# The diagonal scores of a gated linear attention as two products of rounded operands instead of one float32 product

## The chip, the cores and the metric

The kernel runs on one core of one Trainium2 chip. The time is the device time of one execution in microseconds (us); the number to predict is the median of several executions of the changed kernel. Shorter is better. The engines are called as the profile calls them: PE (matrix products, with PEld for its weight loads), DVE (vector), ACT (scalar), POOL (GpSimd), SP (which only issues transfers).

## The reference, cut to what matters

Two layers run after each other on x of shape (8, 512, 256). The first is a gated linear attention over 8 sequences of 512 tokens, the second routes each of the 4096 tokens to one of 8 expert networks.

```python
q = silu(x @ wq); k = sigmoid(x @ wk); v = x @ wv; f = 1.0 - k      # 2 heads of 128 channels
# theta is a cumulative sum of +pi or -pi per token, so cos(theta) is +1 or -1 and sin(theta) is 0
def step(S, inp):                                                   # for each token t
    S = S * exp(g)[..., None] + kt[..., None] * vt[..., None, :]    # g = log f, per channel
    return S, einsum('bhk,bhkv->bhv', qt * scale, S)
out = gla_scan(...) * sigmoid(x @ wg1 @ wg2)
x = x + (layernorm(out) * norm_w) @ wo
x = x + moe(layernorm(x))       # per token: 256 -> 1024 -> 256 by its expert, mixed with the token
```

Token t's output holds the score of the token with itself, the sum over the 128 channels of q times k, and the scores with earlier tokens. The change is about the first of these, the diagonal of the score matrix.

## The kernel before, in words

Every engine has a queue of its own, in an order written out by hand; engines meet at semaphores (`need(engine, semaphore, ...)` waits, `.then_inc` signals). There is no scheduler. Most tensors are slices of one SBUF tensor, `arena`, and the profile shows them all by that name.

The attention phase takes the first 320 us. It is a pipeline over the sequences with nine steps, 0 to 8, each some 36 us. In one step, `step(a, b, c, nxt)`, three sequences are in hand at once: sequence a is projected (q, k, v, gate) and its diagonal is made, sequence b goes through seven "levels" of the decayed scores and its output product, sequence c is normalised, projected by wo, added to x, and its rows are scattered by expert. Step 0 has only a, step 1 has a and b, steps 2 to 7 have all three, step 8 has b and c. `nxt` is the sequence whose x is being normalised for the next step; step 7 has none. In the trace of before step 0 runs from about 10.8 us, step 1 from 32.6, step 4 from 138.0 to 174.5, step 7 from 249.0, step 8 from 286.2 to 322.

What happens to sequence a near the diagonal, by engine:

- POOL multiplies the decays pairwise into a tree of seven sizes (L657, seven instructions), multiplies q by k into `qk` (L662, 128x1024), computes scale and shift for the next x (`norm`, L595 to L601), and multiplies q by the decays (L676, 128x1024, signalled as `s_q0`).
- ACT copies the two halves of v out of PSUM (`v_copy`, L732), takes the sigmoid of the two halves of the gate (`gate_sigmoid`, L833), copies c's transposed rows between them (`x1_copies`), then normalises the next x (`x_norm`, four L759), copies the keys for level 0 (`mix`, four 128x128 L732), writes c's rows (`rows_of`, eight instructions, L849 and L852) and, in the next step, copies the transposed x (`xn_copy`), which PE's first projection there (`k_proj`, L990) reads.
- PE makes the diagonal with one float32 product per head, `diagonal` (L1035): a 128x128 matrix of ones times 512 columns of `qk`, so that every row holds the sum over channels. The profile lists a float32 product as two records. It waits for the gate's sigmoid of its half, since that empties the bank. After the first comes half of b's outputs (L1070, L1071, with c's affinities, L1111), after the second the other half.
- DVE keeps the diagonal of that by a product with the identity (`attn_diagonal`, L1345), between b's gating (L1530) and c's affinities; PE's next `transposes` and the levels wait for it. In step 0 DVE then casts the masks (L1605) ahead of the first level update (L1328). In step 7 it first builds the tables of the expert tiles (`early_tables`, L1406 to L1441, 19 small instructions).

The last phase, from 322 us, runs the expert network tile by tile. Its second half (L1245 to L1250) already uses products of rounded operands of the type fp32r: a high part and a low part, with one record per product.

Of the kernel before, what the change touches and what calls it, by code (L numbers as in the profile page):

```python
# [47 lines left out]
P = 128  # L48
# [32 lines left out]
def build_program(nc, x, wq, wk, wv, wo, wg1, wg2, norm_w, centroids_t, ln_g, ln_b, w1_t, b1, w2_t, b2, out):  # L81
# [31 lines left out]
    with ctx:  # L113
# [35 lines left out]
        qk = lay.take(H * T)  # L149
# [26 lines left out]
        x1_t = lay.take(DC * T)  # L176
# [44 lines left out]
        ones = sb("ones", [P, P], F32)  # L221
        masks = sb("masks", [P, LEVELS * NCH * HALF], U8)
# [78 lines left out]
        s_q0 = sem("q0_ready")  # L301
        s_dz = sem("diag_summed")
# [239 lines left out]
        def _(pool):  # L542
# [91 lines left out]
            def step(a, b, c, nxt):  # L634
# [13 lines left out]
                if a is not None:  # L648
                    dec = decay[a.par]

                    need(pool, s_f0, H, a, H)
                    need(pool, s_state, 5, before(a, 2), 5)
                    for l in range(1, LEVELS + 1):
                        if l > 1:
                            need(pool, s_tree, LEVELS, a, l - 1)
                        two = tree(dec, l - 1).rearrange("p (n two) -> p n two", two=2)
                        pool.tensor_tensor(tree(dec, l), two[:, :, 0], two[:, :, 1], ALU.mult).then_inc(s_tree, 1)  # L657

                    need(pool, s_q, H, a, H)
# [14 lines left out]
                if a is not None:  # L674
                    need(pool, s_o, 2, before(a, 2), 2)
                    pool.tensor_tensor(queries(kq[a.par]), q_raw.rearrange("p (m s) -> p m s", s=2 * P),  # L676
                                       tree(dec, 0).rearrange("p (m s) -> p m s", s=2 * P), ALU.mult).then_inc(s_q0, 1)
# [47 lines left out]
        def _(act):  # L725
            start_at_one(act, [s_wide, s_mix, s_xn, s_f, s_on, s_xnt, s_k, s_qs, s_g1, s_v, s_gate, s_kt, s_ont, s_x1t, s_alpha, s_zn, s_base, s_xl, s_hr])
# [73 lines left out]
            def o_copy(c, i):  # L800
                need(act, s_ot, DC, c, i + 1)
                if i == 0:
                    need(act, s_y, 2, c, 0)
                copy(o_t[:, i * T:(i + 1) * T], bank_c[i][:, :]).then_inc(s_ont, 1)
# [24 lines left out]
            def gate_sigmoid(a, i):  # L829
# [3 lines left out]
                act.activation(gate[a.par][:, i * 512:(i + 1) * 512], bank_a[1 - i][:, :], ACT.Sigmoid).then_inc(s_gate, 1)  # L833

# [20 lines left out]
            def step(a, b, c, nxt):  # L855
# [35 lines left out]
                of(a, v_copy, 0)  # L891
                of(a, v_copy, 1)
                of(a, gate_sigmoid, 0)
# [3 lines left out]
                of(nxt, x_norm)  # L897
                of(a, mix, 0, 0)
                of(a, mix, 0, 1)
                of(c, rows_of)  # L900
# [38 lines left out]
            x_norm(Step(0, 0, 2))  # L939
            pipeline(act, step)  # L940
# [25 lines left out]
        def _(pe):  # L966
# [297 lines left out]
            pe.wait_ge(s_const, 1)  # L1264
            pe.wait_ge(s_wqk, 32)
# [32 lines left out]
        def _(dve):  # L1298
            start_at_one(dve, [*s_stat.values(), *s_mom.values(), s_f0, s_q, s_up, s_pick, s_state, s_og,
# [30 lines left out]
            def pick(b, l):  # L1330
# [4 lines left out]
                for odd in range(2):  # L1335
# [3 lines left out]
                    dve.copy_predicated(picked(attn_t[b.par], l, odd), mask, scores.rearrange("p m (n h) -> p m n h", h=2 ** l)).then_inc(s_pick, 1)  # L1339

# [166 lines left out]
            def states(b):  # L1507

                need(dve, s_kv, 2, b, 1)
                f7 = tree(decay[b.par], LEVELS)  # L1510
# [22 lines left out]
            def step(a, b, c, nxt):  # L1533
# [61 lines left out]
                of(nxt, x_stats)  # L1595
                if nxt is None:
                    early_tables()
# [143 lines left out]
```

## Time and profile before

| what | us |
|---|---|
| median of 3 executions | 609.88 (609.61 to 614.47) |
| the profiled execution's own time | 613.98 |
| its span, from the first to the last instruction | 612.2 |

The rows further down are of the profiled execution. A row of a timeline or of the chain reads: start in us from the span's start, length in us, engine and line, output<-inputs, shapes, xcount for several merged, and in brackets how long the engine stood idle before it and who ended that. Lengths of matmul records contain a tail in which the next one already runs; the chain's pieces don't.

### The profile page before, as it was taken

To read this page: it belongs to the slowest core of one execution; us is meant where nothing else is said; L and a number is where in the kernel's file an instruction comes from. 1 tells how busy PE (TensorE), PEld (TensorE's weight loads), DVE (VectorE), ACT (ScalarE), POOL (GpSimd) and SP (SyncE) were. 2 spreads that over 40 slices of the span, in tenths; PEclk is the share of its full clock that TensorE was granted. 3 is DMA by queue.
4 is the path that set the end of the run, shared out by engine and by line. 5 is a ranking of instruction groups with operands and counts; after the bars stand their busy time and mean duration, and the time that the engine had idled before them with its cause. 6 is when DMAs were issued, how large, how long until landed. Compare 5 with 4: busy or idle time off the path is not lost.

```text
span 612.2 us, 12947 instructions
## 1 busy us (share of the span) xinstructions
PE 568.2 (93%) x3854; PEld 490.3 (80%) x3854; DVE 432.9 (71%) x990; ACT 341.8 (56%) x754; POOL 313.1 (51%) x390
## 2 busy tenths in 40 slices
PE   2988999999999999999779999999999999999991
PEld 1556778687777867777669998999999999999990
DVE  1396895969779597898672445435888888888880
ACT  3464758768586775856564342224565565565550
POOL 7715244564725548253613425335767767767721
PEclk9999999999999999999699999999999999999996
DMA  8920111121112011020469447556765665665400
GB/s 300 417 94 0 35 36 35 70 70 60 46 35 76 30 69 36 13 92 2 124 213 347 168 160 256 190 190 208 231 217 193 225 228 190 239 224 195 142 6 0
DMA packets 25188, 83.61 MB, mean 137 GB/s; under 512 B 3821, under 2 KB 13423, under 8 KB 18992
## 3 DMA queue, kind: packets, MB, share of 16 engines
q1 hardware_dynamic: 16896, 59.57, 27.6%
q0 software_dynamic: 7552, 22.89, 11.4%
q8 instruction: 24, 0.39, 0.3%
q10 hardware_dynamic: 688, 0.52, 0.3%
q14 instruction: 28, 0.23, 0.1%
HBM read 70.35 MB, written 13.53 MB: 137 GB/s over the span
## 4 chain that ended last, share of the span: by engine, by line
PE 81%; DVE 8%; issue 4%; POOL 3%; DMA 2%; ACT 1%; DVEq 0%; ACTq 0%; POOLq 0%
PE bank_a L1215 21%; PE bank_a L990 8%; PE bank_l L978 7%; PE bank_l L1231 6%; PE bank_l L1250 4%; PE bank_l L1245 4%; PE bank_l L1246 4%; PE bank_c L1094 4%; PE bank_a L1019 4%; DVE arena L1328 3%; PE bank_b L1071 3%; PE bank_a L1035 2%; PE bank_a L1028 2%; PE bank_b L1070 2%; PE bank_c L1111 2%
## 5 line engine op out<-in xcount | busy, mean ns | idle before, releaser
L1215 PE MATMUL bank_a<-masks,arena 128*128 128x128 f32 x1248 | 145.9, 275 | 0.0
L1215 PEld LDWEIGHTS bank_a<-masks,arena 128*128 128x128 f32 x1248 | 143.4, 192 | 0.5
L1328 DVE TENSOR_TENSOR arena<-arena 128x256 f32<-128x256 f32 x224 | 92.1, 456 | 12.4 <-PE bank_l L978 11.0
L978 PEld LDWEIGHTS bank_l<-arena,k_mix 128*128 128x128 f32 x448 | 65.2, 197 | 43.7 <-ACT k_mix L732 27.4
L1627 DVE TENSOR_TENSOR arena<-bank_a,b_col 128x512 f32<-128x512 f32 x78 | 53.9, 691 | 63.9 <-PE bank_a L1215 52.7
L683 POOL DMA_INDIRECT arena<-rows_by_expert,take_idx x39 | 47.7, 1223 | 81.7 <-DVE k_mix L1641 79.3
L978 PE MATMUL bank_l<-arena,k_mix 128*128 128x128 f32 x448 | 72.9, 288 | 10.6 <-DVE arena L1339 7.3
L990 PE MATMUL bank_a<-arena 128*128 128x512 f32 x160 | 82.0, 611 | 0.0
L732 ACT ACTIVATE k_mix<-arena 128x128 f32<-128x128 f32 x224 | 60.4, 308 | 35.7 <-DVE arena L1328 30.7
L911 ACT ACTIVATE masks<-bank_b,b_col,g_col 128x128 f32<-128x128 f32 x78 | 31.4, 454 | 60.4 <-PE bank_b L1203 60.4
L1647 DVE TENSOR_TENSOR w_low<-w_sb,w_high 128x2048 fp32r<-128x2048 f32 x27 | 61.9, 2293 | 3.7 <-issue 2.8
L689 POOL TENSOR_SCALAR put_of<-arena,skip 128x1 int32<-128x1 f32 x39 | 61.7, 1583 | 1.0
L921 ACT ACTIVATE h_high<-arena 128x512 fp32r<-128x512 f32 x54 | 31.1, 623 | 53.8 <-PE bank_l L1250 51.2
L657 POOL TENSOR_TENSOR arena<-arena 128x512 f32<-128x512 f32 (+6 forms) x56 | 27.5, 490 | 59.4 <-DVE arena L1489 55.6
L695 POOL DMA_INDIRECT out<-k_mix,put_of x39 | 41.4, 1063 | 24.2 <-DVE k_mix L1641 13.5
L1245 PE MATMUL bank_l<-w_high,h_high 128*128 128x256 f32 x216 | 53.0, 288 | 0.8 <-ACT h_high L921 0.8
L732 ACT ACTIVATE w_high<-w_sb 128x2048 fp32r x27 | 51.2, 1895 | 0.0
L1246 PE MATMUL bank_l<-w_low,h_high 128*128 128x256 f32 x216 | 50.6, 277 | 0.0
L1231 PE MATMUL bank_l<-w_sb,arena 128*128 x192 | 43.7, 381 | 1.3 <-issue 1.3
L732 ACT ACTIVATE arena<-bank_a 128x512 f32<-128x512 f32 x40 | 23.8, 594 | 34.5 <-PE bank_a L1019 28.5
L631 POOL DMA_INDIRECT rows_by_expert<-arena x32 | 33.5, 1048 | 16.6 <-issue 16.6
L1245 PEld LDWEIGHTS bank_l<-w_high,h_high 128*128 128x128 f32 x216 | 40.6, 188 | 1.0 <-issue 1.0
(160 smaller groups left out, 1079.4 us busy)
## 6 DMA issues: line engine op xcount, KB each, us to landing
arena<-w SPq DMA_DIRECT2D x39, 1024.0 KB
arena<-x SPq DMA_DIRECT2D x16, 512.0 KB, 3.5
w_sb<-w SPq DMA_DIRECT2D x8, 1024.0 KB, 14.8
arena<-b SPq DMA_DIRECT2D x1, 1024.0 KB
arena<-rows_by_expert,take_idx POOLq DMA_INDIRECT x39
out<-k_mix,put_of POOLq DMA_INDIRECT x39
rows_by_expert<-arena POOLq DMA_INDIRECT x32
arena<-wk SPq DMA_DIRECT2D x1, 256.0 KB, 4.0
```

What stands on the lines that cost most here:

```text
L683: pool.indirect_dma_start(out=gathered[p].bitcast(I32), out_offset=None, in_=rows, in_offset=bass.IndirectOffsetOnAxis(ap=take_idx[:, n:n ...
L689: pool.tensor_scalar(put_of[:, n:n + 1], gathered[p][:, 2 * D + 1:2 * D + 2], skip[:, n:n + 1], None, ALU.add).then_inc(s_put, 1)
L732: return act.activation(dst, src, ACT.Copy)
L978: ins = pe.matmul(bank, k_mix[l % 2][:, m * P:(m + 1) * P], level_queries(buf, m, l), start=True, stop=True)
L990: return pe.matmul(bank[:, :], w[:, i * width + h * P:i * width + (h + 1) * P], xn_t[:, i * T:(i + 1) * T], start=(i == 0), stop=(i == DC ...
L1215: m = pe.matmul(bank_a[k // 4][:, k % 4 * P:(k % 4 + 1) * P], w1_now[t.par][:, i * F + k * P:i * F + (k + 1) * P], xl_t[t.par % 2][:, i * ...
L1231: m = pe.matmul(bank_l[p][:, 0:D], h_act[:, k * P:(k + 1) * P], w2_sb[:, bass.ds(e * (FC * D) + k * D, D)], start=(k == 0), stop=(k == FC ...
L1245: pe.matmul(bank_l[p][:, 0:D], h_high[:, h], w2_high[p][:, w], start=(k == 0), stop=False)
L1246: pe.matmul(bank_l[p][:, 0:D], h_high[:, h], w2_low[p][:, w], start=False, stop=False)
L1328: dve.tensor_tensor(half, half, factor(decay[b.par], h, l, second), ALU.mult).then_inc(s_up, 1)
L1627: dve.tensor_tensor(h_sb[:, n * 512:(n + 1) * 512].rearrange("p (k t) -> p k t", t=P), bank_a[n][:, :].rearrange("p (k t) -> p k t", t=P), ...
L1647: dve.tensor_tensor(w2_low[t.par % 2], w2_of(e), w2_high[t.par % 2], ALU.subtract).then_inc(s_wlo, 1)
```

## The change

Per head, `diagonal` becomes two products of fp32r operands added up in the same bank: ones times `qk_high`, which is `qk` rounded by an ACT copy, and ones times `qk_low`, which is `qk` minus `qk_high`, by a DVE subtraction. That is two more ACT copies and two more DVE subtractions of 128x512 per step, for 8 steps, and a rounded copy of the ones, once, for which PE waits at the start. `qk_low` is written in place of `qk`; `qk_high` takes the room of `x1_t`, which now shares that of `o_t`.

```diff
-        qk = lay.take(H * T)
+        qk_low = lay.take_rounded("qk_low", H * T)
+        qk = arena[:, lay.at - H * T:lay.at]
...
-        x1_t = lay.take(DC * T)
+        x1_t = o_t
+        qk_high = lay.take_rounded("qk_high", H * T)
...
+            def qk_high_part(a, h):
+                need(act, s_qk, 1, a, 1)
+                need(act, s_dz, H, a, 0)
+                copy(qk_high[:, h * T:(h + 1) * T], qk[:, h * T:(h + 1) * T]).then_inc(s_qkhi, 1)
...
             x_norm(Step(0, 0, 2))
+            act.wait_ge(s_const, 1)
+            copy(ones_r[:, :], ones[:, :]).then_inc(s_ones, 1)
             pipeline(act, step)
...
-                need(pe, s_qk, 1, a, 1)
+                need(pe, s_qkhi, H, a, h + 1)
+                need(pe, s_qklo, H, a, h + 1)
                 need(pe, s_gate, 2, a, h + 1)
-                pe.matmul(bank_a[1 - h][:, :], ones[:, :], qk[:, h * T:(h + 1) * T], start=True, stop=True).then_inc(s_dz, 1)
+                pe.matmul(bank_a[1 - h][:, :], ones_r[:, :], qk_high[:, h * T:(h + 1) * T], start=True, stop=False)
+                pe.matmul(bank_a[1 - h][:, :], ones_r[:, :], qk_low[:, h * T:(h + 1) * T], start=False, stop=True).then_inc(s_dz, 1)
...
             pe.wait_ge(s_const, 1)
+            pe.wait_ge(s_ones, 1)
...
+            def qk_low_part(a, h):
+                need(dve, s_qkhi, H, a, h + 1)
+                w = slice(h * T, (h + 1) * T)
+                dve.tensor_tensor(qk_low[:, w], qk[:, w], qk_high[:, w], ALU.subtract).then_inc(s_qklo, 1)
...
                 of(nxt, x_stats)
+                for h in range(H):
+                    of(a, qk_low_part, h)
                 if nxt is None:
                     early_tables()
```

Two waits come with it whose signals are long there: ACT's first copy into `o_t` for c's affinity product of the sequence before, and DVE's `states` for the tree.

On POOL the order changes in step 0 alone. Names are `arena` throughout: the product q times k is the 128x1024, the decays' tree the rows of falling size, and the product of q with the decays the 128x4x256. Before:

```order
28 L585 AFFINE_SELECT arena<-arena 128x64 x28
29 L657 TENSOR_TENSOR arena<-arena 128x512
30 L657 TENSOR_TENSOR arena<-arena 128x256
31 L657 TENSOR_TENSOR arena<-arena 128x128
32 L657 TENSOR_TENSOR arena<-arena 128x64
33 L657 TENSOR_TENSOR arena<-arena 128x32
34 L657 TENSOR_TENSOR arena<-arena 128x16
35 L657 TENSOR_TENSOR arena<-arena 128x8
36 L662 TENSOR_TENSOR arena<-arena 128x1024
37 L595 TENSOR_SCALAR x_neg_mean<-x_mom 128x4
```

And POOL in step 0 now:

```order
28 L591 AFFINE_SELECT arena<-arena 128x64 x28
29 L671 TENSOR_TENSOR arena<-arena 128x1024
30 L601 TENSOR_SCALAR x_neg_mean<-x_mom 128x4
31 L602 TENSOR_SCALAR x_vareps<-x_mom 128x4
32 L604 TENSOR_TENSOR x_rstd<-x_vareps,minus_half 128x4
33 L607 TENSOR_TENSOR x_shift<-x_neg_mean,x_rstd 128x4
34 L686 TENSOR_TENSOR arena<-arena 128x4x256
35 L662 TENSOR_TENSOR arena<-arena 128x512
36 L662 TENSOR_TENSOR arena<-arena 128x256
```

The tree went from ahead of the product q times k to behind the product with the decays. On ACT in step 0 the place after g1 and the two halves of v (the 128x512 x3 out of bank_a), before:

```order
14 L732 ACTIVATE arena<-bank_a 128x512 x3
15 L833 ACTIVATE arena<-bank_a 128x512 x2
16 L759 ACTIVATE arena<-arena,x_shift,x_rstd 128x256 x4
17 L732 ACTIVATE k_mix<-arena 128x128 x4
18 L732 ACTIVATE arena<-bank_a 128x512
```

And ACT in step 0 now:

```order
15 L744 ACTIVATE arena<-bank_a 128x512 x3
16 L744 ACTIVATE qk_high<-arena 128x512 x2
17 L846 ACTIVATE arena<-bank_a 128x512 x2
18 L744 ACTIVATE k_mix<-arena 128x128 x4
19 L771 ACTIVATE arena<-arena,x_shift,x_rstd 128x256 x4
```

Both rounding copies stand behind the v copies there, and the keys of level 0 ahead of the next x. In the steps 1 to 7 the first rounding copy stands between the two v copies, the second behind them, and the rest is as before. On DVE in step 7, the place where the states (L1519, now L1556) are followed by the tables (L1406, now L1442), now:

```order
303 L1548 COPY arena<-bank_b 128x256
304 L1556 SCALAR_TENSOR_TENSOR arena<-arena,bank_b 128x128 x4
305 L1375 TENSOR_TENSOR qk_low<-arena,qk_high 128x512 x2
306 L1442 TENSOR_TENSOR arena<-arena 128x8
307 L1443 TENSOR_SCALAR arena<-arena 128x8
```

The two subtractions stand ahead of the whole of the tables; before, row L1406 followed L1519 directly.

## Rows read from the trace of the kernel before

**Rows 1.** page, part 1: busy us, share, instructions

```profile
PE 568.2 (93%) x3854; PEld 490.3 (80%) x3854; DVE 432.9 (71%) x990; ACT 341.8 (56%) x754; POOL 313.1 (51%) x390
```

**Rows 2.** middle and last step: length, each engine busy, granted clock

```profile
138.00:174.50 36.50, 36.30 (x213) 28.15 (x213) 29.18 (x87) 26.38 (x72) 19.09 (x28) 1.00 0.17 59
286.20:322.00 35.80, 25.97 (x165) 22.88 (x163) 26.17 (x86) 18.70 (x53) 12.81 (x20) 0.86 0.47 151
```

**Rows 3.** chain that ended last, middle step: start us, us, what

```profile
167.14 0.86 PE bank_a L1028 x4
168.00 0.86 PE bank_a L1035 x2
...
171.89 0.96 PE bank_a L1035 x2
```

**Rows 4.** PE, middle step: start us, us, instruction [idle before]

```profile
176.96 1.10 PE L990 MATMUL bank_a<-arena 128*128 128x512 f32 x2
```

**Rows 5.** chain in the last phase: eight 128x256 products of rounded operands

```profile
508.34 0.96 PE bank_l L1250 x8
```

**Rows 6.** timeline of ACT, the same middle step

```profile
165.44 0.60 ACT L732 ACTIVATE arena<-bank_a 128x512 f32<-128x512 f32 x1 [1.07 <-PE bank_a L1019]
166.36 0.60 ACT L833 ACTIVATE arena<-bank_a 128x512 f32<-128x512 f32 x1 [0.33 <-PE bank_a L1028]
...
168.04 0.60 ACT L833 ACTIVATE arena<-bank_a 128x512 f32<-128x512 f32 x1
...
175.56 0.60 ACT L732 ACTIVATE arena<-bank_a 128x512 f32<-128x512 f32 x1
```

**Rows 7.** groups by line, first 330 us: busy us, mean ns

```profile
L732 ACT ACTIVATE k_mix<-arena 128x128 f32<-128x128 f32 x224 | 60.4, 308 | 35.7 <-DVE arena L1328 30.7 <-PE bank_l L978 2.6 <-issue 2.1
...
L1489 DVE SCALAR_TENSOR_TENSOR arena<-arena 128x512 f32<-128x512 f32 x16 | 11.0, 685 | 7.2 <-ACT arena L786 7.2
...
L786 ACT ACTIVATE arena<-arena 128x512 f32<-128x512 f32 x16 | 10.0, 626 | 0.0
```

**Rows 8.** two-SBUF-input lines of DVE: ns min/median/max

```profile
L1328 DVE TENSOR_TENSOR arena<-arena x224: 399/419/1264, 34.2 to 308.6; 128x256 f32<-128x256 f32 x112
...
L1426 DVE TENSOR_TENSOR arena<-arena,iota_p x2: 160/1120/2080, 278.0 to 375.4; 128x1 f32<-128x1 f32 x2
```

**Rows 9.** timeline of POOL, step 0

```profile
22.13 3.48 POOL L657 TENSOR_TENSOR arena<-arena 128x512 f32<-128x512 f32 x7 [3.78 <-DVE arena L1489]
25.57 2.35 POOL L662 TENSOR_TENSOR arena<-arena 128x1024 f32<-128x1024 f32 x1
...
29.91 2.36 POOL L676 TENSOR_TENSOR arena<-arena 128x1024 f32<-128x1024 f32 x1
```

**Rows 10.** timeline of step 0: PE, ACT and DVE

```profile
10.80 1.94 PE L985 MATMUL bank_a<-ident,arena 128*128 128x128 f32 x8 [10.80 <-ACT arena L759]
...
27.04 0.60 ACT L732 ACTIVATE arena<-bank_a 128x512 f32<-128x512 f32 x1 [1.13 <-PE bank_a L1019]
...
30.80 0.69 DVE L1345 TENSOR_TENSOR arena<-bank_a,ident 128x512 f32<-128x512 f32 x1 [0.33 <-PE bank_a L1035]
31.40 2.75 DVE L1605 CAST masks<-arena 128x3584 uint8<-128x3584 f32 x1
```

**Rows 11.** timeline of step 7: DVE, ACT and POOL

```profile
275.33 0.16 DVE L1406 TENSOR_TENSOR arena<-arena 128x8 f32<-128x8 f32 x1
...
277.16 0.60 ACT L732 ACTIVATE arena<-bank_a 128x512 f32<-128x512 f32 x1 [1.07 <-PE bank_a L1019]
...
277.75 2.36 POOL L676 TENSOR_TENSOR arena<-arena 128x1024 f32<-128x1024 f32 x1
...
281.85 0.69 DVE L1345 TENSOR_TENSOR arena<-bank_a,ident 128x512 f32<-128x512 f32 x1
...
283.40 0.69 DVE L1530 SCALAR_TENSOR_TENSOR arena<-bank_b,arena 128x512 f32<-128x512 f32 x1 [0.86 <-PE bank_b L1071]
...
286.39 0.69 DVE L1530 SCALAR_TENSOR_TENSOR arena<-bank_b,arena 128x512 f32<-128x512 f32 x1 [0.60 <-PE bank_b L1071]
```

More of the change, by code:

```diff
@@ L221, in build_program @@
         ones = sb("ones", [P, P], F32)
+        ones_r = sb("ones_rounded", [P, P], F32R)
         masks = sb("masks", [P, LEVELS * NCH * HALF], U8)
@@ L301, in build_program @@
         s_q0 = sem("q0_ready")
+        s_qkhi = sem("qk_high_ready")
+        s_qklo = sem("qk_low_ready")
+        s_ones = sem("ones_rounded")
         s_dz = sem("diag_summed")
@@ L647, in step, with decay_tree @@
                         gather(n)
-                if a is not None:
+                def decay_tree():
                     dec = decay[a.par]
@@ L657, in step @@
                         pool.tensor_tensor(tree(dec, l), two[:, :, 0], two[:, :, 1], ALU.mult).then_inc(s_tree, 1)
+                if a is not None:
+                    if b is not None:
+                        decay_tree()
                     need(pool, s_q, H, a, H)
@@ L675, in step @@
                     need(pool, s_o, 2, before(a, 2), 2)
+                    need(pool, s_f0, H, a, H)
                     pool.tensor_tensor(queries(kq[a.par]), q_raw.rearrange("p (m s) -> p m s", s=2 * P),
-                                       tree(dec, 0).rearrange("p (m s) -> p m s", s=2 * P), ALU.mult).then_inc(s_q0, 1)
+                                       tree(decay[a.par], 0).rearrange("p (m s) -> p m s", s=2 * P), ALU.mult).then_inc(s_q0, 1)
+                    if b is None:
+                        decay_tree()
             def gather(n):
@@ L725, in _ @@
         def _(act):
[L726 removed]
+            start_at_one(act, [s_wide, s_qkhi, s_mix, s_xn, s_f, s_on, s_xnt, s_k, s_qs, s_g1, s_v, s_gate, s_kt, s_ont, s_x1t, s_alpha, s_zn, s_base, s_xl, s_hr])
             act.dma_start(wg1_sb.rearrange("p (c n) -> p c n", c=DC), wg1.rearrange("(c p) n -> p c n", p=P)).then_inc(s_wvg, 16)
@@ L803, in o_copy @@
                     need(act, s_y, 2, c, 0)
+                    need(act, s_affz, 1, c, 0)
                 copy(o_t[:, i * T:(i + 1) * T], bank_c[i][:, :]).then_inc(s_ont, 1)
@@ L891, in step @@
                 of(a, v_copy, 0)
+                if b is not None:
+                    of(a, qk_high_part, 0)
                 of(a, v_copy, 1)
+                if b is None:
+                    of(a, qk_high_part, 0)
+                of(a, qk_high_part, 1)
                 of(a, gate_sigmoid, 0)
@@ L895, in step @@
                 of(a, gate_sigmoid, 1)
-                of(nxt, x_norm)
+                if b is not None:
+                    of(nxt, x_norm)
                 of(a, mix, 0, 0)
                 of(a, mix, 0, 1)
+                if b is None:
+                    of(nxt, x_norm)
                 of(c, rows_of)
@@ L1298, in _ @@
         def _(dve):
-            start_at_one(dve, [*s_stat.values(), *s_mom.values(), s_f0, s_q, s_up, s_pick, s_state, s_og,
+            start_at_one(dve, [*s_stat.values(), *s_mom.values(), s_qklo, s_f0, s_q, s_up, s_pick, s_state, s_og,
                                s_x1, s_at0, s_aff, s_best, s_route, s_slot, s_hb, s_yb, s_yo])
@@ L1509, in states @@
                 need(dve, s_kv, 2, b, 1)
+                need(dve, s_tree, LEVELS, b, LEVELS)
                 f7 = tree(decay[b.par], LEVELS)
```

## The prediction

> **What bounds the kernel now.** First the page: PE is busy 93% of the span [rows 1], but that is a mean, so the table of stretches comes next. In a middle step PE is busy 36.3 of 36.5 us and DVE 29.2; in the last step of the attention phase PE is busy only 26.0 of 35.8 us, at a granted clock of 0.86 [rows 2]. So in the middle steps every piece taken from PE is worth its full length until another engine comes too late, and in the last step PE is no bound: it follows the levels, which go round between DVE, ACT and PE and begin when DVE is free. Third, the chain that ended last runs through both diagonal products of a middle step, with 0.86 and 0.96 us [rows 3]. There the change hits the bound. Then I looked for whoever arrives second, on the timelines of ACT, DVE and POOL.
>
> **PE's saving.** Before, a step pays 0.86 + 0.96 = 1.82 us for its two diagonals. A product of rounded operands with 256 columns takes 0.96 / 8 = 0.12 us in the last phase [rows 5]. With 512 columns I take 0.22 to 0.24; four of them are 0.9 us. PE saves 0.9 us per step, over eight steps 7.4 us. That is the ceiling, and I go through the steps for what stands against it.
>
> **Steps 2 to 6: the added work fits, but ACT caps the gain.** ACT's first rounding copy goes into the 1.07 us of idle ahead of the second v copy. The second follows that copy: an ACT copy of this size is a record of 0.63 us from SBUF [rows 7], and the next begins some 0.5 us after its start. v copy at 165.44, rounding copy at 165.94, gate sigmoid at 166.46 instead of 166.36, where 0.33 us of idle had been [rows 6]. c's copies slip by 0.1 us, and the second gate sigmoid is free at 168.04 as before, because it waits for PE's gate product, which ends at 168.00 [rows 3, 6]. From there ACT works without a gap until it copies the transposed x at 175.56, done at 176.16 [rows 6]. This block hangs on the gate product, which is ahead of the diagonals, so it doesn't move when they shrink. PE begins the projection that reads this copy at 176.96 [rows 4]; shortened by 0.94 it would be ready at 176.02, and finds its input at about 176.2. The gain is 0.75 us, not 0.94. DVE has two subtractions to add, priced by the nearest instruction of their size with both inputs in SBUF, 0.69 us [rows 7]. DVE stands idle there for 3.6 us, so they are hidden, but POOL's small instructions for the next x may be held up by them for some tenths, and ACT's block with them. I take **0.7 us per step, 3.5 us for five**; bounds 0.4 and 0.94.
>
> **Step 1** has no sequence c, so ACT's block lacks the eight row instructions and comes early. The whole **0.94 us** stays.
>
> **What the subtraction collides with.** The trace has two DVE lines of this kind, two inputs in SBUF. L1328 takes 0.42 us, but 1.26 once; L1426, one element per partition, takes 0.16 us in one place and 2.08 in the other [rows 8]. That long one began at 278.05 and ended at 280.13, and POOL's product L676 ran from 277.75 to 280.11 [rows 11]. So such an instruction of DVE waits until a long POOL product over SBUF is over. The subtraction is of the same kind, and I hold it to the same wait. The Trainium skill states this as a rule (SBUF — State Buffer, section "SBUF: two separate sides"): a DVE instruction with two SBUF inputs and a GpSimd instruction that reads SBUF exclude each other for the whole instruction. By that rule the writing of a rounded type makes no difference, and the forecast stands; without it the first rival below does.
>
> **Step 0: later by 2.2 us.** PE now waits for the copy of the ones, 128x128, 0.31 us by the nearest row [rows 7]; PE had started 0.15 us behind ACT's last piece [rows 10], so everything moves back by about 0.2 us. Without the tree ahead of it, POOL's product q times k runs when q is there, 23.4 to 25.8 us instead of 25.57 to 27.92 [rows 9]; the next x's norm takes 1.9 us (from 28.0 to the 29.91 of the row), and L676 runs from 27.8 to 30.15 instead of 29.91 to 32.27. ACT's second v copy starts at 27.04 + 0.2 [rows 10], the first rounding copy ends at 28.4. So the first subtraction is issued at 28.4 into the middle of L676, and waits until 30.15: done at 30.7. Now POOL is at the tree, whose first instruction takes about 1.0 of the 3.48 us [rows 9], and it stands ahead of the second subtraction: done at 32.3. The diagonals, at 28.7 and 29.7 before, come at 30.8 and 32.35; the second masking of DVE begins at 33.0 instead of 30.80, and the cast of the masks, 2.75 us, at 33.6 instead of 31.40 [rows 10]. The level updates of step 1 stand behind that cast, ACT's copies and PE's products behind them, so +2.2 us go into step 1. Bounds: if the second subtraction gets in ahead of the tree it is +1.3; if POOL goes first both times it is +2.9.
>
> **Step 7: later by 2.1 us.** There is no next x, and DVE goes from the states to the tables at 275.33; it is busy with them until the first masking at 281.85 [rows 11], 6.5 us, of which 1.9 are the wait in L1426. Now the subtractions stand ahead. The first is over by 277.4. The second needs ACT's copy behind the v copy of 277.16, ready at 278.3; L676 has the port from 277.75 to 280.11, so it ends at 280.85. The tables follow, 6.5 - 1.9 = 4.6 us, until 285.45: the masking is late by 3.6 us. DVE had 0.86 and 0.60 us of idle ahead of its two gatings [rows 11], which absorb 1.46. The rest, **2.1 us**, delays the first update of step 8, whose levels begin on DVE; PE's 0.94 us are lost in its wait. Bounds: +1.4 (below) and +3.
>
> **The sum.** +2.2 (step 0) - 0.94 (step 1) - 3.5 (steps 2 to 6) + 2.1 (step 7) = -0.1 us. The last phase keeps its code and its shapes and moves as a whole. On the profiled execution, 613.98 us, this gives 613.9; that one lies 4.1 us above the median of 609.88, which I take as the level. **Forecast 609.7 us: no change.** A measurement of this kernel can tell about 1% (6.1 us) from none.
>
> **Rivals.**
>
> 1. *The subtraction runs beside POOL.* For it: no row shows an instruction with this output type beside a long POOL product. Then the subtractions of step 0 are done at 29.6 us, and step 0 costs nothing. In step 7 the second is done at 279.0, but the tables' own first two-input instruction still waits until 280.1; the masking is late by 2.9, less 1.46: +1.4. Sum: -0.94 - 3.7 + 1.4 = -3.2, **606.7 us**.
> 2. *The full gain*, with ACT early enough and no wait anywhere: -7.4, **602.5 us**. Against it: ACT's gapless block [rows 6] and the tables' length.
> 3. *PE's clock falls in step 1: slower.* In the last step PE, idle for a quarter of the time, ran at the lower of its two levels (1.2 instead of 2.4 GHz) for a share of 0.28 of 35.8 us, 10 us [rows 2]. In the new step 0, PE waits 1.6, 0.9 and, ahead of the first level 1 product, 1.7 us within 8 us. It decides at this point: if that is enough for the clock to fall as it fell there, some 10 us of step 1 run at half speed, half of them hidden behind DVE's levels, and it costs 4 to 5 us: **614 us**. Against it: before, PE idled 1.5 us at the same place and the clock stayed at 1.0. With a longer fall in step 8 too, it reaches 616.
> 4. *The gain is not made*: two rounded products of 512 columns cost as much as the float32 one (it would take 0.45 us each, twice what [rows 5] scale to). Then the two delays alone remain, less what steps keep: +4.3, **614.2 us**.
>
> **Chances.** Forecast 0.52; rival 1 0.24; rival 2 0.04; rival 3 0.15; rival 4 0.05. From these: faster by over 1% 0.06 (rival 2 and the far end of 1), slower by over 1% 0.06 (rival 3 with both falls, rival 4 with the upper bounds), within 1% 0.88. The range reaches from the good end of rival 1, 605.5, to rival 3, 614. The bounds of the forecast itself lie inside: step 0 +1.3 to +2.9, steps 2 to 6 -4.7 to -2.0, step 7 +1.4 to +3.0 give 606.9 to 612.8.
>
> **What the new profile would show.** Right: the four diagonal records of a middle step take 0.9 us on the chain; the subtraction is 0.7 us in steps 1 to 6 but 1.5 us or more in step 0 and step 7, ending just behind POOL's L676; step 1's first level update begins near 36.4 us instead of 34.2; DVE reaches the first masking of step 7 some 3.6 us later within its step; the period of a middle step is 35.8 us instead of 36.5. Wrong: subtractions of one length everywhere (rival 1), a period of 35.6 and an early step 8 (rival 2), a granted clock below 1 in the stretch 32 to 66 us (rival 3). What I don't foresee would be a stall of PE in the middle steps, where a subtraction or rounding copy comes later than the gate's sigmoid.

## The result, and the profile after

The changed kernel takes **608.14 us** (median of 10 executions, 607.55 to 613.42). The kernel before, measured beside it, takes 611.39 us (10 executions, 609.09 to 614.88). The ratio is 0.9951 with a 95% interval of 0.9929 to 0.9974. In a second comparison (run e1) it is 0.9972, 0.9952 to 0.9993, although the two medians differ there by only 0.1 us. So the ratios show a small gain, 0.3 to 0.5%, which is inside the "no change" of 1%. The time is inside the range of the forecast (605.5 to 614), but 1.6 us under the forecast of 609.7.

The profiled execution of the changed kernel has a span of 608.4 us, that of before 612.2. First the busy times, to be held against [rows 1]:

```profile
PE 564.7 (93%) x3854; PEld 494.6 (81%) x3854; DVE 447.3 (74%) x1006; ACT 348.3 (57%) x771; POOL 318.0 (52%) x390
```

Then the table of stretches for a middle step and the last step, against [rows 2]; the columns are length, busy time of PE, PEld, DVE, ACT and POOL, granted clock, share and GB/s of the DMA:

```profile
137.40:173.10 35.70, 35.50 (x213) 28.07 (x212) 30.98 (x90) 27.22 (x74) 19.31 (x28) 1.00 0.18 59
284.98:320.00 35.02, 27.93 (x174) 25.72 (x175) 25.06 (x83) 19.75 (x55) 14.62 (x24) 0.81 0.56 184
```

In the middle step PE is busy 35.50 of 35.70 us: it still bounds, and the step is shorter by what PE lost. DVE carries 1.8 us more, ACT 0.8, both hidden. The last step has a granted clock of 0.81 instead of 0.86.

The chain that ended last, in the same middle step, against [rows 3]:

```profile
167.63 0.23 PE bank_a L1064
167.86 0.24 PE bank_a L1065
...
171.12 0.33 PE bank_a L1064
171.46 0.23 PE bank_a L1065
```

The four pieces add up to 1.03 us, where the two float32 products had 1.82. ACT and PE around them, the timeline, against [rows 4] and [rows 6]:

```profile
163.40 0.60 ACT L744 ACTIVATE arena<-bank_a 128x512 f32<-128x512 f32 x1 [2.69 <-PE bank_a L1047]
163.89 0.62 ACT L744 ACTIVATE qk_high<-arena 128x512 fp32r<-128x512 f32 x1
165.06 0.60 ACT L744 ACTIVATE arena<-bank_a 128x512 f32<-128x512 f32 x1 [0.55 <-PE bank_a L1047]
165.56 0.62 ACT L744 ACTIVATE qk_high<-arena 128x512 fp32r<-128x512 f32 x1
166.08 0.59 ACT L846 ACTIVATE arena<-bank_a 128x512 f32<-128x512 f32 x1
...
175.10 0.57 ACT L744 ACTIVATE arena<-bank_a 128x512 f32<-128x512 f32 x1
```

```profile
175.80 1.10 PE L1018 MATMUL bank_a<-arena 128*128 128x512 f32 x2
```

The rounding copies sit where the prediction put them. ACT's copy of the transposed x is done at 175.67, and PE takes it up at 175.80 without having waited: by the start of the record 0.13 us of room are left; run e3 finds 0.2.

Now the two steps that were to cost something. POOL and DVE in step 0, against [rows 9] and [rows 10]:

```profile
27.04 2.36 POOL L686 TENSOR_TENSOR arena<-arena 128x1024 f32<-128x1024 f32 x1
29.35 6.09 POOL L662 TENSOR_TENSOR arena<-arena 128x512 f32<-128x512 f32 x7
```

```profile
27.63 3.77 DVE L1375 TENSOR_TENSOR qk_low<-arena,qk_high 128x512 fp32r<-128x512 f32 x2 [3.38 <-ACT qk_high L744]
31.32 0.68 DVE L1381 TENSOR_TENSOR arena<-bank_a,ident 128x512 f32<-128x512 f32 x1
32.23 0.69 DVE L1381 TENSOR_TENSOR arena<-bank_a,ident 128x512 f32<-128x512 f32 x1 [0.24 <-PE bank_a L1065]
32.84 2.08 DVE L1644 CAST masks<-arena 128x3584 uint8<-128x3584 f32 x1
34.95 0.77 DVE L1359 TENSOR_TENSOR arena<-arena 128x256 f32<-128x256 f32 x2
```

The two subtractions take 3.77 us together, against 2 x 0.69 undisturbed; the first ends behind POOL's L686, and POOL's tree needs 6.09 us instead of 3.48, as the second subtraction and the cast fall into it. But the cast takes 2.08 us, not 2.75, and step 1's first update comes at 34.95, not 36.4.

DVE in step 7, against [rows 11], with POOL's product:

```profile
271.90 0.69 DVE L1375 TENSOR_TENSOR qk_low<-arena,qk_high 128x512 fp32r<-128x512 f32 x1 [1.19 <-ACT qk_high L744]
273.57 2.33 DVE L1375 TENSOR_TENSOR qk_low<-arena,qk_high 128x512 fp32r<-128x512 f32 x1 [0.98 <-ACT qk_high L744]
275.82 0.15 DVE L1442 TENSOR_TENSOR arena<-arena 128x8 f32<-128x8 f32 x1
...
280.41 0.69 DVE L1381 TENSOR_TENSOR arena<-bank_a,ident 128x512 f32<-128x512 f32 x1
...
284.98 1.41 DVE L1359 TENSOR_TENSOR arena<-arena 128x256 f32<-128x256 f32 x4
```

```profile
272.98 2.37 POOL L686 TENSOR_TENSOR arena<-arena 128x1024 f32<-128x1024 f32 x1
```

The second subtraction waits out L686 and takes 2.33 us. The tables follow without the wait they had before.

To compare steps I use three kinds of marks in each trace: DVE's second product of q in step 0 (q2; L1494 before, L1530 now), its copy ahead of the states (L1511 before, L1548 now; m1 to m8 in steps 1 to 8), and the first level update of step 1 (u1) and of step 8 (u8). These are q2, u1, m7 and u8 in the trace of before:

```profile
22.47 0.69 DVE L1494 TENSOR_TENSOR arena<-bank_a,arena 128x512 f32<-128x512 f32 x1 [0.43 <-ACT arena L794]
...
34.19 1.43 DVE L1328 TENSOR_TENSOR arena<-arena 128x256 f32<-128x256 f32 x4
...
273.74 0.39 DVE L1511 COPY arena<-bank_b 128x256 f32<-128x256 f32 x1
...
288.07 1.41 DVE L1328 TENSOR_TENSOR arena<-arena 128x256 f32<-128x256 f32 x4
```

and q2 and m7 in that of after, whose u1 (34.95) and u8 (284.98) stand above:

```profile
21.91 0.69 DVE L1530 TENSOR_TENSOR arena<-bank_a,arena 128x512 f32<-128x512 f32 x1 [0.43 <-ACT arena L806]
...
269.00 0.42 DVE L1548 COPY arena<-bank_b 128x256 f32<-128x256 f32 x1
```

The table holds differences of their start times. "Before, again" is a second profiled execution of the kernel before (run e8).

| us | before | before, again | after | after, again (e1) |
|---|---|---|---|---|
| q2 to u1 (rest of step 0) | 11.72 | 11.72 | 13.04 | 13.02 |
| u1 to m1 | 21.00 | 23.12 | 22.08 | 21.00 |
| m1 to m2 (step 1) | 33.91 | 33.91 | 33.28 | 33.27 |
| m2 to m3, m3 to m4 | 36.48, 36.43 | 36.48, 36.47 | 35.67, 35.67 | 35.72, 35.70 |
| m4 to m5, m5 to m6 | 37.30, 37.38 | 36.47, 36.47 | 35.69, 35.70 | 35.70, 35.70 |
| m6 to m7 | 37.04 | 36.74 | 35.96 | 35.94 |
| m7 to u8 (rest of step 7) | 14.33 | 14.33 | 15.98 | 15.98 |
| u8 to m8 | 23.93 | 21.93 | 22.79 | 22.25 |

Two things in it differ between two executions of one kernel, and the second trace of before was needed to see them. First, the trace on which the prediction was made has periods of 37.3 us in steps 4 and 5. There DVE stood idle although PE's product was done; once this was

```profile
188.06 0.76 DVE L1328 TENSOR_TENSOR arena<-arena 128x256 f32<-128x256 f32 x2 [0.98 <-PE bank_l L978]
```

In the second trace of before these waits are absent, and all its periods are 36.47 us up to step 6. Secondly, u1 to m1 depends on whether PE's granted clock fell in step 1. The stretch from 32 to 57 us in the four traces, in the order before, before again, after, after again:

```profile
32.00:57.00 25.00, 21.57 (x110) 14.45 (x111) 21.54 (x49) 14.63 (x46) 6.16 (x9) 1.00 0.15 45
```

```profile
32.00:57.00 25.00, 22.87 (x104) 15.64 (x103) 19.93 (x46) 13.74 (x41) 5.80 (x8) 0.86 0.13 43
```

```profile
32.00:57.00 25.00, 22.87 (x105) 15.76 (x104) 20.93 (x44) 13.77 (x41) 8.38 (x13) 0.86 0.14 43
```

```profile
32.00:57.00 25.00, 21.60 (x112) 14.18 (x111) 21.43 (x48) 13.74 (x41) 8.89 (x13) 1.00 0.13 43
```

Each kernel has one trace at a granted clock of 1.00 (the number behind POOL's) and one at 0.86.

### The profile page after: what moved, and what is told of

It is laid out like the page before. It is cut to its first block, busy times and chain, and to the rows that moved or that the text cites. A ratio compares the mean times of both kernels' runs of the same rounds, so it can differ in the third digit from the quotient of the medians.

```text
span 608.4 us, 13011 instructions
## 1 busy us (share of the span) xinstructions
PE 564.7 (93%) x3854; PEld 494.6 (81%) x3854; DVE 447.3 (74%) x1006; ACT 348.3 (57%) x771; POOL 318.0 (52%) x390
## 4 chain that ended last, share of the span: by engine, by line
PE 84%; DVE 7%; issue 3%; DMA 2%; POOL 1%; ACT 1%; DVEq 0%; ACTq 0%; POOLq 0%
PE bank_a L1245 21%; PE bank_a L1018 11%; PE bank_l L1006 8%; PE bank_l L1261 6%; PE bank_c L1124 5%; PE bank_a L1047 5%; PE bank_l L1280 4%; PE bank_l L1275 4%; PE bank_l L1276 4%; PE bank_b L1101 2%; PE bank_b L1100 2%; PE bank_a L1056 2%; PE bank_b L1086 2%; PE bank_c L1141 2%; PE bank_b L1233 1%
## 5 line engine op out<-in xcount | busy, mean ns | idle before, releaser
L1359 DVE TENSOR_TENSOR arena<-arena 128x256 f32<-128x256 f32 x224 | 94.5, 468 | 8.2 <-PE bank_l L1006 8.1
L1006 PEld LDWEIGHTS bank_l<-arena,k_mix 128*128 128x128 f32 x448 | 68.0, 204 | 36.7 <-ACT k_mix L744 24.6
L1006 PE MATMUL bank_l<-arena,k_mix 128*128 128x128 f32 x448 | 74.4, 294 | 5.9 <-DVE arena L1370 4.6
L637 POOL DMA_INDIRECT rows_by_expert<-arena x32 | 33.6, 1049 | 16.9 <-issue 16.9
```

Source lines behind the costliest of these rows:

```text
L1006: ins = pe.matmul(bank, k_mix[l % 2][:, m * P:(m + 1) * P], level_queries(buf, m, l), start=True, stop=True)
L1359: dve.tensor_tensor(half, half, factor(decay[b.par], h, l, second), ALU.mult).then_inc(s_up, 1)
```

## The experiments

Eleven kernels ran. Those named together shared a chip: e1 to e4, e5 to e8, e9 to e11. All ratios are to the kernel before on that chip. The diffs are against the changed kernel, except for e9.

**e1, the changed kernel again.** No edit.

> The changed kernel once more, so that the next three have it on their own chip and its clock pattern is seen a second time. Expected: 608 us, 3 us under the kernel before; period of a middle step 35.7 us. Theory A (the fall of PE's clock in step 0 comes from the waits that the change put there): the granted clock falls again near 33 us. Theory B (chance of one execution): it doesn't.

Measured: 609.17 us against 609.27, ratio 0.9972 (0.9952 to 0.9993); periods of 35.70 us; the clock stayed at 1.00 in step 1. So B on the clock. The ratio gives a gain nearer to 0.3% here, the medians give 0.1 us instead of the 3 us that were expected. The executions of this kernel stand in two groups, five from 607.33 to 607.87 and seven from 609.16 to 609.45, so a median can lie in either.

**e2, the float32 product with all the added work.**

```diff
-                pe.matmul(bank_a[1 - h][:, :], ones_r[:, :], qk_high[:, h * T:(h + 1) * T], start=True, stop=False)
-                pe.matmul(bank_a[1 - h][:, :], ones_r[:, :], qk_low[:, h * T:(h + 1) * T], start=False, stop=True).then_inc(s_dz, 1)
+                pe.matmul(bank_a[1 - h][:, :], ones[:, :], qk_plain[:, h * T:(h + 1) * T], start=True, stop=True).then_inc(s_dz, 1)
```

`qk_plain` is `qk_high` read as float32.

> All the added work stays (rounding copies, subtractions, their waits, the orders of step 0), but each diagonal is again one float32 product, of the ones by the rounded high part; the low part is subtracted and waited for, but left out of the sum. Theory A (the gain per step is PE's own, 1.80 us of records against 1.03): 0.77 us come back in each of steps 1 to 6, period 36.45 us, and nothing in step 7, where PE waits anyway: 612.5 to 613 us. Theory B (most of the gain of steps 4 to 6 and 8 was a stall of DVE of 1 us each that the kernel before had): if the stall hangs on the float32 product it comes back too, periods of 37.3 us in the late steps, 615 to 616 us; if it hangs on something else that the change moved, the periods stay at 36.45.

Measured: 613.91 us, ratio 1.0081 (1.006 to 1.0102), 4.7 us above e1. DVE's copy ahead of the states, m4 and m5 on its timeline:

```profile
163.42 0.42 DVE L1548 COPY arena<-bank_b 128x256 f32<-128x256 f32 x1
```

```profile
199.89 0.42 DVE L1548 COPY arena<-bank_b 128x256 f32<-128x256 f32 x1
```

They are 36.47 us apart, the undisturbed period of before. 36.47 - 35.70 = 0.77 us per step is what the rounded products bring; six steps make 4.6 us, about the 4.7 of the times. Theory A holds. The stalls are not tied to the float32 product: none here. With all the added work and no saving the kernel is 0.8% slower than before, 4.6 us. Its marks against those of before, again, show 4.0 us of that: 1.65 from q2 to u1, 0.16 in step 1, 1.64 from m7 to u8 and 0.5 in step 8; steps 2 to 6 pay nothing (36.47 in both).

**e3, the high part alone.**

```diff
-                need(pe, s_qklo, H, a, h + 1)
...
-                pe.matmul(bank_a[1 - h][:, :], ones_r[:, :], qk_high[:, h * T:(h + 1) * T], start=True, stop=False)
-                pe.matmul(bank_a[1 - h][:, :], ones_r[:, :], qk_low[:, h * T:(h + 1) * T], start=False, stop=True).then_inc(s_dz, 1)
+                pe.matmul(bank_a[1 - h][:, :], ones_r[:, :], qk_high[:, h * T:(h + 1) * T], start=True, stop=True).then_inc(s_dz, 1)
...
-                for h in range(H):
-                    of(a, qk_low_part, h)
```

> Only the high part: one rounded product per head; the low product, the subtractions and the waits for them are left out, so the diagonal is that of the rounded q times k. The rounding copies stay, so ACT's work is that of the changed kernel. Theory A (ACT's gapless block caps the saving of a middle step; PE comes 0.13 us behind the copy of the transposed x now): period 35.55 us. Theory B (no cap): another 0.48 us per step, period 35.2 us. Both: without the subtractions, first update of step 1 at 34.2 instead of 34.95 us, and step 7's tables start with the states, but run into POOL's long product, first update of step 8 some 2 us earlier within the step. Sum: A 604.5 us, B 602.4 us.

Measured: 604.13 us, ratio 0.9922 (0.9897 to 0.9947), period 35.50 us. PE sheds another 0.47 us of records per step, but the period falls by 0.2. The rest is here, PE ahead of its first projection:

```profile
173.04 1.13 PE L1018 MATMUL bank_a<-arena 128*128 128x512 f32 x2 [0.24 <-ACT arena L744]
```

with ACT's copy at

```profile
172.41 0.58 ACT L744 ACTIVATE arena<-bank_a 128x512 f32<-128x512 f32 x1
```

So ACT's block does cap a middle step, at 36.47 - 35.50 = 0.97 us under before. q2 to u1 is 10.60 us, m7 to u8 13.07: without subtractions both are even shorter than before.

**e4, the orders of step 0 undone.**

```diff
                 if a is not None:
-                    if b is not None:
-                        decay_tree()
+                    decay_tree()
...
-                if b is not None:
-                    of(a, qk_high_part, 0)
+                of(a, qk_high_part, 0)
                 of(a, v_copy, 1)
...
-                if b is not None:
-                    of(nxt, x_norm)
+                of(nxt, x_norm)
                 of(a, mix, 0, 0)
                 of(a, mix, 0, 1)
```

> The change with the orders of step 0 undone: POOL's decay tree ahead of q times k again, ACT's first rounding copy between the v copies and the next x ahead of the keys, as in the other steps. Worked out from the rows: q times k is done at 27.9 us, the first rounding copy holds up the second v copy until 28.5 us and with it gate, diagonals and maskings; the cast ends near 35.1 instead of 34.9 us. So theory A (the new order hardly matters): 608.1 to 608.5 us. Theory B (the subtractions then miss POOL's long product and the tree, and PE's clock stays up): 1 us less, 607. Theory C (the new order is what keeps step 0 cheap): 1.5 to 2.5 us more, 610.

Measured: 607.91 us, ratio 0.9976 (0.9952 to 1.0); eleven of the twelve executions took 606.99 to 610.47 us, one 1173.33, which I can't explain; without it the median is 607.87. By time it is nearest to theory A, but the median is below both A's band and e1's 609.17, so the times don't show a gain of the new order. By mechanism there is something of B and C: both subtractions now take 0.69 us,

```profile
28.09 0.69 DVE L1366 TENSOR_TENSOR qk_low<-arena,qk_high 128x512 fp32r<-128x512 f32 x1 [3.81 <-ACT qk_high L741]
29.10 0.69 DVE L1366 TENSOR_TENSOR qk_low<-arena,qk_high 128x512 fp32r<-128x512 f32 x1 [0.31 <-ACT qk_high L741]
```

and u1 comes 12.26 us behind q2 instead of 13.04; but PE then waits 1.33 us for ACT's keys, which stand behind the next x again, and q2 to m1 is 35.59 us against 35.12 of the changed kernel in a trace with the same falls of the clock. By these two traces the new order is worth half a microsecond.

**e5, POOL's product early in step 7.** Its four lines become the function `q0_product`.

```diff
+                if a is not None and nxt is None:
+                    q0_product()
                 if c is not None:
                     need(pool, s_zn, TJ, c, 0)
...
                 if a is not None:
-                    need(pool, s_o, 2, before(a, 2), 2)
-                    need(pool, s_f0, H, a, H)
-                    pool.tensor_tensor(queries(kq[a.par]), q_raw.rearrange("p (m s) -> p m s", s=2 * P),
-                                       tree(decay[a.par], 0).rearrange("p (m s) -> p m s", s=2 * P), ALU.mult).then_inc(s_q0, 1)
+                    if nxt is not None:
+                        q0_product()
```

> The changed kernel, but in step 7 POOL's product of q with the decays stands ahead of the scale and shift for sequence c instead of behind them. It then runs from 269.9 to 272.3 us and the second subtraction, which waited 1.64 us for it, finds the port free. Theory A (that wait is the cost of step 7): first update of step 8 1.5 us earlier within its step, 606.6 us. Theory B (the wait is absorbed, or the first subtraction and the norm take its place): no change, 608.1 us.

Measured: 608.31 us, ratio 0.9963 (0.9937 to 0.9989). DVE and then POOL in step 7:

```profile
271.78 0.85 DVE L1381 TENSOR_TENSOR qk_low<-arena,qk_high 128x512 fp32r<-128x512 f32 x1 [1.19 <-ACT qk_high L750]
273.45 0.69 DVE L1381 TENSOR_TENSOR qk_low<-arena,qk_high 128x512 fp32r<-128x512 f32 x1 [0.82 <-ACT qk_high L750]
```

```profile
269.73 2.36 POOL L675 TENSOR_TENSOR arena<-arena 128x1024 f32<-128x1024 f32 x1
```

With POOL's product out of the way the second subtraction takes 0.69 us, and m7 to u8 falls from 15.98 to 14.39. That is theory A in the trace, 1.6 us. The time, 608.31, is that of theory B; it can't be told from e1 on another chip, with executions again in two groups, 606.46 to 607.51 and 609.11 to 610.01, and one at 613.06.

**e6, the cast of the masks early in step 0.**

```diff
                 of(nxt, x_stats)
+                if b is None:
+                    dve.wait_ge(s_mask, 1)
+                    dve.tensor_copy(masks[:, :].rearrange("p (l m s) -> p l m s", m=PAIRS, s=HALF),
+                                    mask_f.rearrange("p (l s) -> p l s", s=HALF).unsqueeze(2).broadcast_to([P, 2 * LEVELS, PAIRS, HALF])).then_inc(s_mask, 1)
                 for h in range(H):
                     of(a, qk_low_part, h)
+                if b is None:
+                    dve.wait_ge(s_mask, 2)
...
                 of(c, route)
-                if b is None:
-                    dve.wait_ge(s_mask, 1)
...
-                    dve.wait_ge(s_mask, 2)
```

> The changed kernel, but in step 0 the cast of the masks (2.08 us) stands ahead of the two subtractions, in the 3.38 us in which DVE waits for the first rounding copy, instead of behind the second masking. Theory A (DVE alone sets the first level update of step 1): it comes at 32.9 instead of 34.95 us, and the whole is 2 us faster, 606.1 us. Theory B (PE's level products or POOL's late tree come next): 0.5 us or less.

Measured: 606.3 us, ratio 0.9925 (0.9896 to 0.9954). DVE in step 0, then POOL:

```profile
23.87 2.77 DVE L1636 CAST masks<-arena 128x3584 uint8<-128x3584 f32 x1
27.34 1.29 DVE L1375 TENSOR_TENSOR qk_low<-arena,qk_high 128x512 fp32r<-128x512 f32 x2 [0.70 <-ACT qk_high L744]
...
31.85 1.22 DVE L1359 TENSOR_TENSOR arena<-arena 128x256 f32<-128x256 f32 x2 [1.28 <-PE bank_l L1006]
```

```profile
22.40 2.36 POOL L671 TENSOR_TENSOR arena<-arena 128x1024 f32<-128x1024 f32 x1 [4.36 <-DVE arena L1530]
24.84 1.89 POOL L601 TENSOR_SCALAR x_neg_mean<-x_mom 128x4 f32<-128x4 f32 x1
...
28.65 2.38 POOL L686 TENSOR_TENSOR arena<-arena 128x1024 f32<-128x1024 f32 x1
```

u1 comes 10.22 us behind q2 instead of 13.02. More than expected: POOL's small L601 was held up by the cast (1.89 us instead of 0.25), which moved L686 behind both subtractions, so they run undisturbed. Now PE waits for L686 (1.09 us), and that sets the first update. Not all of it is kept: u1 to m1 is 21.82 us instead of 21.00, both at a clock of 1.00, so m1 comes 2.0 us earlier behind q2 than in e1 (32.05 against 34.03).

**e7, both moves.**

> The two moves together. If both act and don't meet: 3.5 us under the changed kernel, 604.6 us, 1.1% under the kernel before. If only one acts: 606 to 606.6 us.

Measured: 605.73 us, ratio 0.9915 (0.9885 to 0.9945). q2 to u1 10.23, m7 to u8 14.38 us: both act in the trace and don't meet. The time is 1.1 us above the 604.6 that were expected for this, and only 0.6 below e6.

**e8, the kernel before again.** No edit.

> The kernel before once more, for its trace: DVE stood idle for about 1 us ahead of the level-4 update in steps 5, 6 and 8 though PE's product was done. Theory A (a property of the program): the three stalls are there again, at the same places, and the periods of steps 4 to 6 are 37.3 us again. Theory B (of that one execution): periods of 36.45 us throughout and a span near 609 us.

Measured: 611.47 us (609.2 to 614.48), ratio 1.0003. B: the waits and the periods of 37.3 us are not in this execution, so they are no fixed property of the program. Its span of 610.2 is 1 us longer than expected; it had the low clock in step 1.

**e9, both moves on the kernel before.** The edits are those of e5 and e6.

> The kernel before (float32 products, its own order in step 0) with both moves of the last runs: the cast of the masks ahead of the diagonals in step 0, the product of q with the decays early in step 7. Theory A (both moves only take back what the change costs in steps 0 and 7): in step 0 the chain goes through POOL and the next x to the keys, and the cast now meets POOL's tree and product; in step 7 PE's outputs come next behind the tables. So the first update of step 1 is at most 0.5 us earlier and that of step 8 at most 0.5: 609.0 to 609.8 us. Theory B (they are gains of their own, to which the change adds nothing): 3 us less, 606.5 us.

Measured: 613.45 us, ratio 1.0057 (1.0034 to 1.008), **slower**, and outside both theories. POOL and PE in step 0:

```profile
21.64 5.26 POOL L657 TENSOR_TENSOR arena<-arena 128x512 f32<-128x512 f32 x7 [3.53 <-DVE arena L1494]
26.87 2.35 POOL L662 TENSOR_TENSOR arena<-arena 128x1024 f32<-128x1024 f32 x1
```

```profile
33.92 0.69 PE L983 MATMUL bank_l<-arena,k_mix 128*128 128x128 f32 x4 [2.33 <-ACT k_mix L737]
```

The cast holds POOL's tree up for 1.8 us (5.26 instead of 3.48), with it q times k, the next x, and the keys that stand behind it on ACT; q2 to u1 is 12.67 us instead of 11.72. In step 7 the early product changes nothing, 14.34 against 14.33. It only shifts the tables' wait, from the 2.08 us of their later instruction (L1426 in [rows 8], 0.16 us here) to their first, which now runs into the product:

```profile
275.31 1.63 DVE L1411 TENSOR_TENSOR arena<-arena 128x8 f32<-128x8 f32 x1
```

The 0.4 us that remain go into DVE's idle time ahead of its gating, where it waits for PE's outputs (1.27 instead of 0.86 us). So in these places neither move is a gain of its own; e7's belongs to the change's new order and its subtractions. The trace shows 0.95 of the 3.6 us in step 0, and 1.5 us from u1 to m1, where the clock fell once (22.54 against 21.00 at 1.00); the rest stays open.

**e10, the tables between the subtractions.** On top of e7:

```diff
-                for h in range(H):
-                    of(a, qk_low_part, h)
+                of(a, qk_low_part, 0)
                 if nxt is None:
                     early_tables()
+                of(a, qk_low_part, 1)
```

> The changed kernel with both moves and, in step 7, the tables between the two subtractions instead of behind them. DVE then doesn't wait 0.82 us for the second rounding copy, and the second subtraction is done at 275.1, just ahead of PE's second diagonal at 275.4. Theory A (DVE alone sets the first update of step 8): 0.8 us earlier, 605.0 us. Theory B (PE's outputs, done at 278.0, come next): 0.3 to 0.5 us. Either is within what a measurement can tell; the trace decides.

Measured: 605.24 us, ratio 0.9927 (0.99 to 0.9953). DVE in step 7:

```profile
275.25 0.69 DVE L1381 TENSOR_TENSOR qk_low<-arena,qk_high 128x512 fp32r<-128x512 f32 x1
275.86 0.68 DVE L1387 TENSOR_TENSOR arena<-bank_a,ident 128x512 f32<-128x512 f32 x1
```

m7 to u8 is 13.52 us instead of 14.37: theory A, 0.85 us, though the medians, 605.24 and 605.70, can't tell them apart.

**e11, both moves again**, beside e9 and e10.

> The changed kernel with both moves again, on the chip of the two others: 605.7 us as before, first update of step 8 14.4 us behind the states' copy of step 7.

Measured: 605.7 us, ratio 0.9933 (0.9911 to 0.9955); m7 to u8 14.37 us. As expected. The versions e7, e10 and e11 lie 4 to 4.6 us under the kernel before. The changed kernel did not run on their chips; its two medians, 608.14 and 609.17, are 2.4 and 3.5 us above e7 and e11.

## Why the prediction was right, and where it missed

The forecast, no change, held by its range. It said -0.1 us. That the number came so near is in part luck: the level it started from, 609.88, is a median of three executions, and the ten of the comparison have 611.39. From there -0.1 gives 611.3, 3.1 us above the measured time; in e1's comparison the medians do differ by just 0.1.

Against the undisturbed trace of before (e8) the trace of after, which has the same clock in step 1, is shorter by 610.2 - 608.4 = 1.8 us, of which 1.0 is u1 to m1, where the low clock cost the kernel before more. By the terms of the sum, with steps compared by the marks and the traces of e8 and of after or e1:

| term | predicted | measured |
|---|---|---|
| step 0, to the first update | +2.2 | +1.5 (13.04 - 11.72, and 0.15 ahead of q2) |
| step 1 | -0.94 | -0.64 |
| steps 2 to 6 | -3.5 | -3.9 (five of 0.77 to 0.81) |
| step 7 | +2.1 | +1.65 (15.98 - 14.33) |
| step 8 | 0 | +0.3 to +0.9 |

**PE's saving.** The step that failed here is the price of a rounded product: "with 512 columns I take 0.22 to 0.24; four of them are 0.9 us". Three of the four pieces are that; the one behind c's affinities (L1141) is 0.33. 1.03 us instead of 0.9, a saving of 0.79 instead of 0.94. The extra 0.1 us stood in [rows 3]: the float32 product in that place cost 0.96, the other 0.86, and of b's outputs, too, a pair takes 0.32 us behind c's affinities and 0.22 elsewhere, in both traces. So it belongs to the place and stays; the prediction took it away with the old product and left it out of the new one. Step 1 got 0.64. There e2 takes 34.07 us and the changed kernel 33.28, so PE saves 0.79 as in the other steps, and the added work costs 0.16 against the 33.91 of before; by which wait stays open.

**Steps 2 to 6.** The total was right to 0.4 us, for the wrong reason. The prediction had ACT's block take the saving down to 0.75. The block is there, but it allows 0.97 us (e3), and PE's own saving of 0.77 (e2) is what the steps show. The cap was taken 0.2 us too early: the block runs 0.1 us shorter from PE's gate product to the end of the copy (8.05 instead of 8.16 us), and the projection was timed by the start of its record rather than of its piece on the chain.

**Step 0.** The collision was called right: first subtraction until L686 is over, second behind the tree's first instruction. By the prediction the cast begins 10.93 us behind q2 (33.6 against 22.67), and it does (32.84 against 21.91). The rounded ones cost 0.15 us of the 0.2: PE starts 0.30 us behind ACT's last piece of x instead of 0.15. What failed is the cast's own price. The prediction carried it along at 2.75 us. But in [rows 10] it had itself waited, from 31.40 until POOL's L676 of [rows 9] was over at 32.27; undisturbed it takes 2.0 to 2.1 (2.08 here, 2.00 in e9). That is 0.67 of the 0.7 us by which the term was too large. A price read from a row must be asked whether a wait is in it. The Trainium skill (SBUF — State Buffer, section "SBUF: two separate sides") says that a DVE operation in a two-port mode also takes the pair that it shares with GpSimd for its whole length, not only one with two SBUF inputs; the cast has one input in SBUF, and the traces agree: 2.77 us against L671, and POOL's L601 1.89 instead of 0.25 in e6, the tree 5.26 instead of 3.48 in e9; in which mode the cast ran no trace shows. The prediction had used this rule for the subtraction, and I forgot it for the cast, again in the expectation for e6; that for e9 named the collision and put no price on it. The prediction also missed that the tables' first instruction (L1406) is of the kind with two SBUF inputs; e9's 1.63 us show it.

**Step 7.** The waits came where they were foreseen: second subtraction 2.33 us, tables 4.6, masking 3.3 us later within its step (predicted 3.6). Only sizes were off, as +1.65 lies within its bounds of +1.4 to +3. e5 takes the port's wait away and the term goes to +0.06; e10 takes the wait for ACT as well and makes it -0.8.

**Step 8** was thought to move as a whole. PE waits 3.38 us ahead of c's ranks now, 0.94 before,

```profile
285.12 0.43 PE L1152 MATMUL bank_c<-arena 128*128 128x32 f32 x2 [3.38 <-DVE arena L1419]
```

and its clock stands at the lower level (1.2 GHz) from 285.36 for 13.65 us in this trace and for 10.24 in e1; before it was 10.24 and 6.83. u8 to m8 is 21.93 us at 6.83, 22.25 at 10.24 and 22.79 at 13.65; the 23.93 of the first trace of before, also at 10.24, contain DVE's third wait. Each kernel shows two lengths, and 10.24 is one of both, so these traces don't show that PE's wait sets the length.

**The rivals.** Rival 1, a subtraction beside POOL, gave 606.7 us, slightly nearer to the time than the forecast (1.4 against 1.6 us); its mechanism is refuted by 2.33 and 0.69 us for the same instruction with and without L686. Rival 2 had one of its two conditions: ACT is early enough in the middle steps (e3). The other, no wait anywhere, failed in steps 0 and 7, and the products cost more. Rival 3: the clock did fall in step 1, but it does so in the kernel before too, for 3.41 us twice and not for 10. From the two traces of each kernel such a pair of falls costs 1.1 us in the changed kernel (22.08 - 21.00) and 2.1 in the one before (23.12 - 21.00), not the 4 to 5 of the rival. Rival 4 fell with the 1.03 us.

**What stays open.** The medians differ by 3.3 us in the first comparison and by 0.1 in the second, the ratios of both exclude 1, and the terms above sum up to -0.6 to -1.1 us. Of the executions of before in the first two comparisons 9 of 35 took 612 us or more, of the changed kernel 1 of 22. The profile of before that showed DVE's three waits is such an execution (613.98). So part of the larger difference may be that the changed kernel had fewer of these; why DVE waits there, and whether the change has a hand in it, no run here shows.

## What to carry to other kernels

Where a piece costs more in one place than in another, ask whether the place or the instruction pays for it, before one is replaced. Before a row's duration goes into a sum, look at what ran on the engine that shares its port at that time: the same cast is 2.0 or 2.8 us, the same subtraction 0.7 or 2.3. Where added work is to be hidden, move the neighbour that collides with it, and check on the kernel before whether the move is worth anything by itself: here the two moves give 2.4 to 3.5 us with the change, and the kernel before is 3.6 us slower with them. And take a second profile before reading a stall as a property of a program.

## What the runs showed of the hardware

- Two rounded products of 512 columns (fp32r, ones as weights) take 0.47 us on the chain and 0.56 behind c's affinity products, one float32 product 0.86 and 0.96 in the same places.
- A conversion by DVE from float32 to uint8 with a single SBUF input (128x3584, 2.0 us) holds up POOL's instructions, a 128x4 one too (1.89 instead of 0.25 us), and is held up by POOL's long products (2.77 us), like a subtraction with two inputs in SBUF.
- Not every instruction of POOL holds up such a subtraction: in a middle step it takes 0.66 us although POOL's 128x8 instruction L618 (163.52 to 165.19) is by its record still running when it starts (164.91).
- The same program shows a PE clock of 1.00 or 0.86 from 32 to 57 us in different executions.
